# Joining two heads' values in one bank, and accumulating the first queries' scores, in the opening and ending of a transformer block

### What is the reference?

```python
x = x + 0.5 * ffn(layernorm(x))
x = x + attn(layernorm(x))
x = x + 0.5 * ffn(layernorm(x))
# ffn:  (silu(x @ w_gate.T) * (x @ w_up.T)) @ w_down.T, hidden size 1024
# attn: rows scaled to unit norm * gamma; q of 16 heads, k and v of 4 heads of 64 columns;
#       rotary positions on q and k; scores * 64 ** -0.5; causal mask; softmax; @ v; @ w_out
```

### What does the change do?

In the opening and the ending alone, the values lie with 64 columns of zeros beside them: `value_alone` gives a head's high or low values with the zeros on one side or the other. Three products (high values with both halves of the probabilities, low values with the high half) of two heads accumulate in one bank, an even head in one half of the partitions and an odd head in the other. ScalarE's `outputs_hi` then reads the bank itself, VectorE has a new `outputs_lo`, and `small_half`, `add_large_half` and GpSimd's `outputs_lo` are no longer called there. The scores of the first 128 queries are there two matmuls of 128 columns that accumulate, in place of one of 256 columns; `mask_max` adds the mask itself, and ScalarE's `low_copy` and GpSimd's `low_mask` are no longer called. The loop keeps its jobs; its values lie in the new tile as well, and `y_out` now shares memory with `q_rot` and `rotated_k`, so two rotary jobs wait for an earlier store. The lists of the opening and the ending are in new orders on all engines, and gamma is loaded later.

```diff
+        v_parts = sb("v_parts", [P, 6 * KV_HEADS + 1, DH], F32R)
+        def value_alone(t, j, s):
+            first = 6 * (2 * t + j // 2) + j % 2 + 3 * s
+            return v_parts[:, first:first + 2].rearrange("p s d -> p (s d)")
...
                 if i == 0:
                     sp.dma_start(eye_sb[:], eye).then_inc(eye_in, 16)
+                if i == W_GATE_UP - 1:
                     sp.dma_start(gamma_sb[:], gamma).then_inc(gamma_in, 16)
-                if i == W_GATE_UP - 1:
                     sp.dma_start(x_in[:], rows(x, 1)).then_inc(x_loaded, 16)
...
             def rope_add(i):
...
+                if i == 0:
+                    pool.wait_ge(x_sent, turn.at(x_sent, 16))
...
             def outputs_hi():
...
-                act.wait_ge(o_sum, turn.at(o_sum, 2 * c["OT"] + 2))
-                nc.scalar.activation(o_t[0][:, t, jp].rearrange("p g s -> p (g s)"), o_sums[:], ACT.Copy
-                                     ).then_inc(o_hi, 1)
+                src = o_sums
+                if turn.now is None:
+                    act.wait_ge(o_ready, turn.at(o_ready, 2 * c["OT"] + 2))
+                    src = bank[O_BANK]
+                    c["V"] += 2
+                else:
+                    act.wait_ge(o_sum, turn.at(o_sum, 2 * c["OT"] + 2 - GROUPS))
+                nc.scalar.activation(o_t[0][:, t, jp].rearrange("p g s -> p (g s)"), src[:], ACT.Copy).then_inc(o_hi, 1)
...
             def mask_max(pair):
...
-                        mask_sb[:, SEQ - keys:SEQ] if second_tile else part, -DH ** -0.5, 3.4e38, ALU.add, ALU.min,
+                        mask_sb[:, SEQ - keys:SEQ] if masked_here else part, -DH ** -0.5, 3.4e38, ALU.add, ALU.min,
...
+            def outputs_lo():
+                t, jp = c["OT"] // 2 % NT, c["OT"] % 2
+                dve.wait_ge(o_hi, turn.at(o_hi, c["OT"] + 1))
+                nc.vector.tensor_tensor(o_t[1][:, t, jp].rearrange("p g s -> p (g s)"), bank[O_BANK][:],
+                                        o_t[0][:, t, jp].rearrange("p g s -> p (g s)").bitcast(F32), ALU.subtract
+                                        ).then_inc(o_lo, 1)
+                c["OT"] += 1
...
             def scores(pair):
...
+                    if t == 0 and turn.now is None:
+                        for s in range(2):
+                            last = nc.tensor.matmul(dst[:, 0:P], q_t[:, j, g, 0:P], k_t[:, j, s, 0:P],
+                                                    start=s == 0, stop=s == 1)
+                        continue
                     if t == 0:
                         last = nc.tensor.matmul(dst, q_t[:, j, g, t * P:t * P + P], k_t[:, j, :, 0:P],
                                                 start=True, stop=True)
...
             def values(n):
...
-                else:
-                    pe.wait_ge(o_sum, turn.at(o_sum, c["O"]))
+                elif turn.now is not None:
+                    pe.wait_ge(o_sum, turn.at(o_sum, c["O"] - GROUPS))
+                elif n % 2 == 0:
+                    pe.wait_ge(o_lo, turn.at(o_lo, c["O"] // 2))
                 for kb in range(t + 1):
+                    if turn.now is None:
+                        for v, s in ((0, 0), (1, 0), (0, 1)):
+                            last = nc.tensor.matmul(bank[O_BANK][:], value_alone(kb, j, v), p_t[n % 2][s][:, kb],
+                                                    start=n % 2 == 0 and kb == 0 and v + s == 0,
+                                                    stop=n % 2 == 1 and kb == t and s == 1)
+                        continue
                     for s in range(2):
-                        last = nc.tensor.matmul(bank[O_BANK][:], v_halves[:, kb, j], p_t[n % 2][s][:, kb],
+                        last = nc.tensor.matmul(bank[O_BANK][:], value_pair(kb, j), p_t[n % 2][s][:, kb],
                                                 start=kb == 0 and s == 0, stop=kb == t and s == 1)
```

The start of the opening's list on TensorE and on ScalarE, as one of the new orders:

```diff
-            x_transposes("ff"), keep_warm(3)
+            keep_warm(3), x_transposes("ff")
...
-            split_hi(0), normal_rows(x2), split_hi(1), split_hi(2), x_hi(xf_t), tanh(), split_hi(3), split_hi(4)
+            split_hi(0), normal_rows(x2), x_hi(xf_t), split_hi(1), split_hi(2), tanh(), split_hi(3), hidden_hi()
```

More of the change, by code:

```diff
@@ L143, in build @@
                 pass
-        sb("under_rotated_k", [P, 2, 2, SEQ])
+        y_out = sb("y_out", [P, NT, DIM])
+        sb("under_rotated_k", [P, 2, SEQ])
         o_sums = sb("o_sums", [P, GROUP * P])
@@ L161, in build, with value_places, value_pair @@
         O_BANK, G_BANK, U_BANK, D_BANK, LAST_BANK = 4, 5, 6, 7, 0
+        def value_places(t, s, turn):
+            if turn.now is None:
+                by_pair = v_parts[:, 0:6 * KV_HEADS].rearrange("p (i b) d -> p i b d", b=6)
+                return by_pair[:, 2 * t:2 * t + 2, 3 * s:3 * s + 3:2]
+            first = 12 * t + 2 + s
+            return v_parts[:, first:first + 10:3].rearrange("p (a e) d -> p a e d", a=2)
+        def value_pair(t, j):
+            first = 3 * (4 * t + j) + 2
+            return v_parts[:, first:first + 2].rearrange("p s d -> p (s d)")
+        def value_alone(t, j, s):
+            first = 6 * (2 * t + j // 2) + j % 2 + 3 * s
+            return v_parts[:, first:first + 2].rearrange("p s d -> p (s d)")
         def rotation(i):
@@ L341, in row_add @@
                 pool.wait_ge(rope_mul, turn.at(rope_mul, c["Q"] + 1))
+                if part == "ending" and t == 0 and i == 0:
+                    pool.wait_ge(x_sent, turn.at(x_sent, 16 + 16 * (BATCH - 2)))
                 pool.wait_ge(t_ready, turn.at(t_ready, c["T0"] + (TILE0_DONE[part][i] if t else 0)))
@@ L406, in _ @@
             c["T0"] = -1
-            powers(), powers(), split_lo(4), hidden_lo(), split_lo(5), hidden_lo(), hidden_lo(), hidden_lo()
-            split_lo(10), powers(), hidden_lo(), split_lo(11), row_add("opening", 0, 0), row_add("opening", 0, 1)
-            row_add("opening", 0, 2), row_add("opening", 1, 0), row_add("opening", 1, 1), hidden_lo()
+            powers(), hidden_lo(), split_lo(4), powers(), split_lo(5), hidden_lo(), hidden_lo(), hidden_lo()
+            powers(), split_lo(10), split_lo(11), row_add("opening", 0, 0), row_add("opening", 0, 1)
+            row_add("opening", 0, 2), row_add("opening", 1, 0), row_add("opening", 1, 1), hidden_lo(), hidden_lo()
             pool.wait_ge(x_sent, turn.at(x_sent, 16))
[L412 to L415, removed]
+            row_add("opening", 1, 2), normalise(), normalise(), normalise(), normalise(), normalise(), hidden_lo()
+            normalise(), normalise(), hidden_lo(), normalise(), powers()
             c["T"] += TRANSPOSES["opening"]
+            c["OT"] += JOBS["OT"]
             before = dict(c)
@@ L435, in _ @@
             powers(), row_add("ending", 0, 0), row_add("ending", 0, 1), row_add("ending", 0, 2)
[L436 to L440, removed]
+            row_add("ending", 1, 0), row_add("ending", 1, 1), row_add("ending", 1, 2), normalise(), normalise()
+            normalise(), normalise(), normalise(), normalise(), normalise(), normalise(), hidden_lo(), hidden_lo()
+            hidden_lo(), powers(), hidden_lo(), hidden_lo(), hidden_lo(), hidden_lo(), hidden_lo()
         @block.scalar
@@ L629, in split_lo @@
                 _, dst, k = pieces[i]
-                scale = 1.0 if k is None else gamma_sb[:, k:k + 1]
-                nc.vector.scalar_tensor_tensor(out=dst[1], in0=stage(i), scalar=scale, in1=dst[0].bitcast(F32),
-                                               op0=ALU.mult, op1=ALU.subtract).then_inc(w_lo, 1)
+                if k is None:
+                    nc.vector.tensor_tensor(dst[1], stage(i), dst[0].bitcast(F32), ALU.subtract).then_inc(w_lo, 1)
+                else:
+                    nc.vector.scalar_tensor_tensor(out=dst[1], in0=stage(i), scalar=gamma_sb[:, k:k + 1],
+                                                   in1=dst[0].bitcast(F32), op0=ALU.mult, op1=ALU.subtract
+                                                   ).then_inc(w_lo, 1)
             def statistics(src):
@@ L754, in value_halves @@
                         "p (a e d) -> p a e d", a=2, e=2)
-                    pair = v_halves[:, t].rearrange("p (a e) (s d) -> p a (e s) d", a=2, s=2)
-                    last = nc.vector.tensor_copy(pair[:, :, 0:4:3], vals)
+                    last = nc.vector.tensor_copy(value_places(t, 0, turn), vals)
                 settle(last)
@@ L760, in value_halves @@
                         "p (a e d) -> p a e d", a=2, e=2)
-                    pair = v_halves[:, t].rearrange("p (a e) (s d) -> p a (e s) d", a=2, s=2)
-                    last = nc.vector.tensor_tensor(pair[:, :, 1:3], vals, pair[:, :, 0:4:3].bitcast(F32), ALU.subtract)
+                    last = nc.vector.tensor_tensor(value_places(t, 1, turn), vals, value_places(t, 0, turn).bitcast(F32), ALU.subtract)
                 last.then_inc(v_done, 1)
@@ L859, in _ @@
```

(15 more changed lines are left out.)

130 lines of the change are left out of this document (55 added, 75 removed).

### Where does the old version spend its time?

How to read it: one execution, slowest core, us unless ns; L and a number is a source line. 1 busy time by engine, 2 the same in 40 slices (tenths; PEclk the granted TensorE clock), 3 DMA queues, 4 the chain that set the end, 5 groups by cost and what they waited for, 6 DMA issues and landing times.

```text
span 592.4 us, 13551 instructions
## 1 busy us (share of the span) xinstructions
PE 560.4 (95%) x4308; PEld 525.4 (89%) x4308; DVE 435.9 (74%) x1302; ACT 395.0 (67%) x1045; POOL 382.4 (65%) x368
## 2 busy tenths in 40 slices
PE   6889988999999999999999999999999999988997
PEld 2877777989999999999999999999999999777897
DVE  4768886859867795868867695868867696888632
ACT  3564993479736895379826896379926896379722
POOL 0666772887739765696838875686838875476523
PEclk9999998999999999999999999999999999989999
DMA  7410000350006200260005300170004400000000
GB/s 251 141 69 3 1 1 20 83 131 2 19 19 156 56 18 0 62 169 0 18 18 134 79 18 0 41 189 0 18 18 116 96 0 0 18 2 2 1 18 19
DMA packets 28089, 29.68 MB, mean 50 GB/s; under 512 B 2976, under 2 KB 25888, under 8 KB 28064
## 3 DMA queue, kind: packets, MB, share of 16 engines
q1 hardware_dynamic: 28064, 29.37, 19.0%
HBM read 8.39 MB, written 2.10 MB: 18 GB/s over the span
## 4 chain that ended last, share of the span: by engine, by line
PE 59%; ACT 13%; issue 10%; DVE 8%; SPq 5%; POOL 3%; DMA 1%; POOLq 0%; DVEq 0%; ACTq 0%
PE bank L928 40%; PE bank L937 7%; PE bank L1049 5%; ACT probs L528 5%; PE bank L1027 4%; SPq L273 3%; PE bank L1023 2%; SPq L262 2%; ACT hid L555 1%; DVE hid L812 1%; PE bank L923 1%; ACT xn L464 1%; DVE rope_s L700 1%; ACT o_sums L540 1%; DMA q_t<-rotated 1%
## 5 line engine op out<-in xcount | busy, mean ns | idle before, releaser
L381 POOL TENSOR_TENSOR probs<-probs,inv_sum 128x512 f32<-128x512 f32 (+1 forms) x64 | 94.0, 1470 | 43.7 <-DVE inv_sum L789 43.5
L528 ACT ACTIVATE probs<-probs,neg_max 128x128 f32<-128x128 f32 (+1 forms) x256 | 113.1, 450 | 1.6 <-DVE neg_max L779 1.6
L390 POOL TENSOR_TENSOR hid_lo<-hid,hid_hi 128x512 fp32r<-128x512 f32 x64 | 83.8, 1314 | 22.4 <-ACT hid_hi L563 21.6
L928 PE MATMUL bank<-xf_t_hi,gate_hi 128*128 128x256 f32 x256 | 75.2, 294 | 5.3 <-DVE hid L812 2.1
L928 PE MATMUL bank<-down_hi,hid_hi 128*128 128x256 f32 x256 | 72.6, 283 | 1.9 <-POOL hid_lo L390 1.9
L928 PE MATMUL bank<-xf_t_hi,up_hi 128*128 128x256 f32 x256 | 72.1, 282 | 0.0
L400 POOL TENSOR_TENSOR o_t_lo<-o_sums,o_t_hi 128x512 fp32r<-128x512 f32 x32 | 41.8, 1305 | 46.7 <-ACT o_t_hi L547 46.6
L928 PE MATMUL bank<-xf_t_lo,gate_hi 128*128 128x256 f32 x256 | 71.6, 280 | 0.0
L928 PE MATMUL bank<-xf_t_hi,gate_lo 128*128 128x256 f32 x256 | 71.6, 280 | 0.0
L928 PE MATMUL bank<-down_lo,hid_hi 128*128 128x256 f32 x256 | 71.4, 279 | 0.0
L928 PE MATMUL bank<-down_hi,hid_lo 128*128 128x256 f32 x256 | 71.4, 279 | 0.0
(11 more groups left out here) (128 smaller groups left out, 1896.5 us busy)
## 6 DMA issues: line engine op xcount, KB each, us to landing
q_t<-rotated SPq DMA_DIRECT2D x96, 128.0 KB, 2.7
k_t<-rotated_k SPq DMA_DIRECT2D x48, 128.0 KB, 2.7
x_in<-in_x SPq DMA_DIRECT2D x7, 256.0 KB, 2.8
out<-y_out SPq DMA_DIRECT2D x7, 256.0 KB, 2.1
probs<-in_w_qkv SPq DMA_DIRECT2D x4, 384.0 KB, 3.3
probs<-in_w_gate SPq DMA_DIRECT2D x2, 512.0 KB, 6.0
probs<-in_w_up SPq DMA_DIRECT2D x2, 512.0 KB, 6.9
probs<-in_w_down SPq DMA_DIRECT2D x2, 512.0 KB, 5.7
```

The source lines that it names most:

```text
L381: nc.gpsimd.tensor_tensor(part, part, inv_sum[:, slot].unsqueeze(2).broadcast_to([P, GROUP, keys]), ALU.mult).then_inc(p_done, 1)
L390: nc.gpsimd.tensor_tensor(hid_lo[:, slot].rearrange("p c n -> p (c n)"), hid[:, slot], hid_hi[:, slot].rearrange("p c n -> p (c n)").bitca ...
L528: last = nc.scalar.activation(part, part, ACT.Exp, bias=neg_max[:, slot, g:g + 1], scale=-1.0, accum_out=row_sum[:, slot, g:g + 1])
L928: last = nc.tensor.matmul(dst, a[x], b[y], start=start and i == 0, stop=stop and i == 2, skip_group_check=shared)
```

### What were the times without the change?

| | |
|---|---|
| median of three runs | 595.22 us (594.51 to 595.42) |
| profiled execution, its own time | 594.24 us |
| span of its profile | 592.4 us |
| TensorE busy, share | 560.4 us, 95% |
| VectorE busy | 435.9 us, 74% |
| ScalarE busy | 395.0 us, 67% |
| GpSimd busy | 382.4 us, 65% |
| chain that ended last, share of TensorE | 59% |
| chain, share of ScalarE | 13% |

### What happened to the run time?

Change in run time: -1.5%.

The changed kernel takes 586.95 us (median, 585.86 to 587.88) where the kernel before takes 595.32 us beside it: a ratio of 0.9853, with a 95% interval of 0.9828 to 0.9878. It is faster by 8.4 us.

The account below looks back on a forecast made before the run. ScalarE was taken to bound attention in the opening and ending, with TensorE becoming the limit; 3 to 4 us a stage net of added products and order losses, little from the first 45 us: 6 us in all, 589 us, range 582 to 596.

Parts of the forecast that it names:

- The step that failed: Opening and ending attention: 3 to 4 us a stage from the chain, net of added products, less what new orders spoil.
- an even head's product no longer waits for the bank: Opening and ending attention: an even head's product need not wait until the head before is emptied out; no size given.
- ScalarE's load: Opening and ending: ScalarE hardly idle; copies of bank halves (4.7 us) and first scores (2.9 us) go, 7.6 us a stage.
- TensorE becomes the limit: Opening and ending: twelve more value products, 2.8 us a stage, make TensorE, already near 13.4 of 15 us, the limit.
- The short products: First queries' scores in opening and ending: same columns in 32 instructions in place of 16, 1 us allowed.
- The strongest rival: Short products cost as much as longer ones and TensorE was the limit: each stage 2 us longer, 599 us; slower 0.18.
- The head: Opening's first 45 us, where weights arrive: little gain expected.
- The loop: Six middle turns: order kept, time unchanged apart from one wait for a store that should long have landed.

### Why was the prediction right, and where its steps were not?

The time was forecast at 589 us with a range of 582 to 596, and 586.95 us was measured. The direction was right, and the account behind it was right on TensorE and ScalarE and wrong on the orders. That the time came within 2 us is in part luck: the attentions gave more than was counted, and a loss in the opening's head that was not counted took some of it back.

**The main cause.** The kernel is 8.4 us faster because in the attention of the opening and of the ending TensorE no longer runs dry: those two stretches shrank by 6.7 and 5.1 us, and TensorE's busy time in stretches of 15 us there went from 13.2 to 13.6 us to 14.95 to 15.00. The work taken off ScalarE and GpSimd makes that possible, and the new orders are what turns it into time. With both mechanisms in the old orders the kernel took 596.85 us, against 595.73 before: no gain at all. With the new orders and neither mechanism, the old jobs put back by hand in one placement, it took 622.14 us. The new orders with one mechanism took 601.45 us (values joined) and 605.94 us (first scores accumulated). Only both with the new orders gave 586.95. Which of the many moved jobs matter was not tried.

**The step that failed** is the one that counted 3 to 4 us a stage from the chain "less what the new orders spoil". It took the orders for a small loss and the removed work for the gain. Measured, the removed work alone is worth nothing in the old orders. The joined values alone cost 3.4 us there. Up to 2.9 us of that can be the added products, for that is what the kernel before took longer with them alone; but then the 4.7 us a stage taken off ScalarE brought nothing. The prediction counted that an even head's product no longer waits for the bank. By the code it is the odd head's that does not wait, and the even head's still waits, now until ScalarE and VectorE have read the bank of the pair before. In the old lists those reads and the next probabilities stood behind other jobs, and with both mechanisms TensorE waited 2.0 us twice in the opening; the changed kernel has neither wait. That these waits are what the new lists save is read from the traces and was not tried by itself. The accumulated scores alone gave 2.5 us.

**ScalarE's load.** The prediction held that ScalarE was the pace and took 7.6 us a stage off it; the profiles show 7.8 (395.0 to 379.5 us over two stages). The pace is borne out by a dose: with eight evictions a stage split in four, ScalarE was busy 2.3 us longer over both stages and the kernel before took 2.3 us longer (598.04 against 595.75 us), while the kernel after lost nothing by the like (587.01 against 586.95).

**TensorE becomes the limit.** Right, and shown by a dose: twelve more products of 512 columns in each stage, 2.8 us a stage as four take 0.94 us, cost the kernel after 5.6 us, all of it. The kernel before paid 2.9 us for the same dose.

**The short products.** The prediction allowed 1 us for 32 products of 128 columns in place of 16 of 256, the first queries' scores of a stage. In the chain eight of the short ones take 0.84 us and eight of the long ones 0.95, so 3.4 us in place of 1.9: 1.5 us a stage. The strongest rival said that short products cost as much as longer ones; that is nearly so (0.105 against 0.118 us), but TensorE had slack before, so the 599 us that the rival forecast did not come.

**The head.** The prediction gave the first 45 us little. The head, up to the first query product, is in fact the term that ran against the gain: 47.6 us against 43.7 in the two profiles. Some of it is chance, for the old head took 43.7 to 47.6 us in seven profiles, the shortest two where the first weights came 1 to 2 us earlier than in the others. By the means (46.0 and 48.0 us) and by the changed kernel with the old head (585.89 us; its interval overlaps 586.95's) the new orders of the head cost 1 to 2 us. One job of VectorE on 128x2 numbers takes 2.35 us there in place of 0.15, since the new orders start a long job of GpSimd just ahead of it; TensorE waits 2.1 us longer for what follows. So the terms were mis-sized against each other: the attentions gave 11.8 us and not 6 to 8, the head took 2 to 4 and not nothing.

**The loop.** Right: five turns took 338.2 and 338.0 us, so the new wait for a store and the moved tile cost nothing there.

**The clock.** A term that the prediction left out. Before, TensorE stood still late in the opening and was then granted 0.50, 1.2 GHz, for about 3 us; 24 products and four transposes took 3.75 and 1.12 us there, against 2.83 and 0.66 elsewhere, 1.4 us in all. In the ending twelve products took 2.19 us against 1.42. By these rows an estimate of 2 us of the 11.8 us is the clock that no longer falls. The Trainium skill ("TensorE: Matmul & The Clock Gate", Part 1) says that the array's clock falls to half when it has been idle and rises again with activity; the traces here agree in these places: in the changed kernel's head TensorE stood still from 18.4 to 22.2 us, the clock was 0.50 from 21 us and 1.00 again from 28 us on, with TensorE busy in between. Not every stop was followed by a fall: after 2.1 us without work in the head of the kernel before the clock stayed at 1.00.

### What carries over to other kernels?

When engines run fixed lists, a change of the mechanism and the order of the lists must be priced together: alone, each of the two lost or gave nothing here (596.85 us for the mechanisms in the old lists, 622.14 us for one placement of the old jobs in the new lists, against 595.7), together they gave 8.4 us. Ask of every shared bank who reads it last and how many jobs stand ahead of that read. And test the limit with a dose: 2.8 us of TensorE's work a stage, in two stages, cost 2.9 us before and 5.6 after, and 1.2 us a stage of ScalarE's cost 2.3 us before and nothing after, which says more than busy shares of 95% and 67%.

### What did the hardware show that was not expected?

GpSimd held VectorE up in the head. VectorE's subtraction of two tiles of 128x1024 took 1.22 us alone and 3.02 us where GpSimd's like job was running, and it ended 1.1 us behind GpSimd's; a job of 128x2 took 2.40 us in place of 0.16 and ended with GpSimd's. The Trainium skill ("SBUF — State Buffer", Who interferes with whom) says that an instruction of VectorE with two inputs in SBUF and one of GpSimd that reads SBUF exclude each other, and that the later one waits for the whole of the earlier. These rows agree: the delay is the rest of GpSimd's job and not a share of it. The profile shows the wait as a long instruction and not as idle time. In the kernel that moved that subtraction and one more to a time when GpSimd was idle, the whole took 582.89 us, 4.1 us less. That is more than the subtraction's own 1.8 us: TensorE had waited 3.7 us for it and then ran 36 products in 6.81 us, most of it at a clock of 0.50, where 24 take 2.83 at full clock. The next weights' transfers began 7.6 us earlier as well, and the two parts were not told apart. At least one such meeting is left in that kernel: the 128x2 job that takes 2.33 us behind GpSimd's, in place of 0.15.
